# Moving the routing of one token group and the norm of another across a stage boundary in a six-stage transformer kernel

### What does this kernel compute?

```python
x = x + _L1_attn_ref(_layernorm(x), Wq, Wk, Wv, Wo)                # rotary attention
x = x + _L1_ffn_ref(_layernorm(x), nw, nb, wg, inter_w, ...)       # last stage

# in _L1_ffn_ref, S = 4096 tokens, 8 experts, capacity 512:
attn_out = layer_norm(x, nw, nb)
logits   = attn_out @ wg
idx      = argmax(softmax(logits))
mask1    = one_hot(idx, 8)
locations = cumsum(mask1, axis=0) - mask1      # a token's place in its expert, in order of tokens
mask1   *= locations < capacity
# each token's row goes to (expert, place); experts run on 512 rows each; rows come back weighted
out = res_mlp * coef[:, :1] + moe * coef[:, 1:] + x
```

### Which lines change?

After the last turn, the rotary attention now also routes group 6 and takes the moments and the norm of group 7. The last stage keeps the routing of group 7, and adds group 7's gain and offset (`dve_pass`) to the residual stream after the first weights.

```diff
@@ rotary attention, TensorE
                         def last(g):
+                            r = g - 2
                             att.pe_OT(pe, g)
+                            pe.wait_ge(routing.sent_ready, r)
+                            routing.pe_transpose(pe, r)
                             att.pe_y(pe, g, W("b_woT"))
+                            routing.pe_gates(pe, r, bank[0])
+                            routing.pe_rank(pe, r, bank[0])
@@ rotary attention, ScalarE
+                        def last(g):
+                            att.act_copy_OT(act, g)
+                            routing.act_copy(act, g - 2)
@@ rotary attention, VectorE
+                        def last(g):
+                            att.dve_add(dve, g)
+                            dve.wait_ge(att.x_done, g)
+                            routing.dve_moments(dve, g - 1)
+                            routing.dve_choose(dve, g - 2, bank[0])
+                            routing.dve_normalise(dve, g - 1)
+                            routing.dve_assign(dve, g - 2, bank[0])
@@ rotary attention, GpSimd
+                        def last(g):
+                            routing.pool_powers(pool, g - 1)
+                            routing.pool_send(pool, g - 2)
@@ last stage, TensorE
-                        routing.pe_transpose(pe, GROUPS - 2)
+                        routing.pe_transpose(pe, GROUPS - 1)
                         up(0)
-                        routing.pe_gates(pe, GROUPS - 2, bank[1])
+                        routing.pe_gates(pe, GROUPS - 1, bank[1])
                         up(1)
-                        routing.pe_transpose(pe, GROUPS - 1)
-                        routing.pe_rank(pe, GROUPS - 2, bank[1])
+                        routing.pe_rank(pe, GROUPS - 1, bank[1])
                         down(0)
-                        routing.pe_gates(pe, GROUPS - 1, bank[1])
                         up(2)
-                        routing.pe_rank(pe, GROUPS - 1, bank[1])
                         down(1)
                         down(2)
                         transpose_places(0)
@@ last stage, ScalarE
-                        routing.act_copy(act, GROUPS - 2)
+                        routing.act_copy(act, GROUPS - 1)
                         gelu(0)
                         gelu(1)
-                        routing.act_copy(act, GROUPS - 1)
                         gelu(2)
@@ last stage, VectorE
-                        r = GROUPS - 2
-                        routing.dve_moments(dve, r + 1)
-                        routing.dve_choose(dve, r, bank[1])
-                        routing.dve_normalise(dve, r + 1)
-                        routing.dve_assign(dve, r, bank[1])
-                        routing.dve_pass(dve, r + 1)
-                        routing.dve_choose(dve, r + 1, bank[1])
-                        routing.dve_assign(dve, r + 1, bank[1])
+                        routing.dve_choose(dve, GROUPS - 1, bank[1])
+                        routing.dve_assign(dve, GROUPS - 1, bank[1])
                         weights_1()
+                        routing.dve_pass(dve, GROUPS - 1)
                         keep_mlp(0)
@@ last stage, GpSimd
-                        routing.pool_powers(pool, GROUPS - 1)
-                        routing.pool_send(pool, GROUPS - 2)
                         routing.pool_send(pool, GROUPS - 1)
```

More of the change, by code:

```diff
@@ L1962, in front_0 @@
                                 spread_k(g, 0, h)
-                        turns(act, front_0, turn, lambda g: att.act_copy_OT(act, g))
+                        def last(g):
+                            att.act_copy_OT(act, g)
+                            routing.act_copy(act, g - 2)
+                        turns(act, front_0, turn, last)
                     @block.vector
@@ L2033, in turn @@
                             bsteps.end()
-                        turns(dve, front, turn, lambda g: att.dve_add(dve, g))
+                        def last(g):
[5 more added lines that the diff above has]
+                            routing.dve_assign(dve, g - 2, bank[0])
+                        turns(dve, front, turn, last)
                     @block.gpsimd
@@ L2061, in _ @@
                         pool.wait_ge(places_cleared, 16 * (E1 + 1))
-                        turns(pool, first, turn, lambda g: None)
+                        def last(g):
+                            routing.pool_powers(pool, g - 1)
+                            routing.pool_send(pool, g - 2)
+                        turns(pool, first, turn, last)
         def experts_1(routing):
```

### What did one profiled run look like?

How to read it: one execution, slowest core, us unless ns; L and a number is a source line. 1 busy time by engine, 2 the same in 40 slices (tenths; PEclk the granted TensorE clock), 3 DMA queues, 4 the chain that set the end, 5 groups by cost and what they waited for, 6 DMA issues and landing times. The chain is left out here.

```text
span 1106.5 us, 33321 instructions
## 1 busy us (share of the span) xinstructions
PE 914.9 (83%) x14062; PEld 644.2 (58%) x14062; DVE 595.3 (54%) x2091; ACT 420.6 (38%) x742; POOL 231.8 (21%) x281
## 2 busy tenths in 40 slices
PE   5999858774899999999587888768888887887885
PEld 2555536663677777777345555544566666565554
DVE  3445347774566565554456666546677676230024
ACT  2334434441444544443034343424333333443330
POOL 2114011110110001110122312102243443310055
PEclk9899969997899999999678898968888888799998
DMA  7887801113200000000244333000100000213324
GB/s 259 280 300 276 329 22 45 44 44 93 92 1 1 1 1 1 1 1 1 76 138 125 96 91 91 11 21 13 24 23 23 23 23 23 77 58 104 105 72 91
DMA packets 46436, 85.68 MB, mean 77 GB/s; under 512 B 5577, under 2 KB 27337, under 8 KB 45769
## 3 DMA queue, kind: packets, MB, share of 16 engines
q1 hardware_dynamic: 43216, 77.26, 21.7%
q0 software_dynamic: 3072, 6.30, 2.1%
HBM read 68.07 MB, written 8.65 MB: 69 GB/s over the span
## 5 line engine op out<-in xcount | busy, mean ns | idle before, releaser
L1290 PEld LDWEIGHTS bank<-ew,f_hidden 128*128 128x128 f32 x1024 | 124.1, 192 | 29.7 <-issue 29.7
L193 POOL TENSOR_SCALAR variance<-moments 128x4 f32<-128x4 f32 x48 | 10.9, 228 | 597.1 <-DVE moments L172 597.1
L1348 ACT ACTIVATE f_hidden<-bank,small 128x512 f32<-128x512 f32 x128 | 87.2, 687 | 104.0 <-PE bank L1279 103.3
L1290 PE MATMUL bank<-ew,f_hidden 128*128 128x128 f32 x1024 | 124.3, 275 | 0.0
L1279 PE MATMUL bank<-f_zT,ew 128*128 128x512 f32 x256 | 123.6, 606 | 0.0
L1449 DVE SCALAR_TENSOR_TENSOR X<-bank,f_share,X 128x128 f32<-128x128 f32 x256 | 72.0, 344 | 95.6 <-PE bank L1290 95.6
L533 ACT ACTIVATE S<-S 128x512 f32<-128x512 f32 x64 | 40.4, 631 | 147.1 <-DVE S L518 147.1
L495 PE MATMUL bank<-KX,qT 32*32 32x128 f32 x2048 | 84.1, 309 | 3.3 <-issue 3.3
L495 PEld LDWEIGHTS bank<-KX,qT 32*32 32x32 f32 x2048 | 66.6, 121 | 15.9 <-issue 11.4
L514 DVE TENSOR_REDUCE top<-bank 128x16 f32<-128x512 f32 x64 | 44.2, 691 | 48.4 <-PE bank L495 47.2
L2260 ACT ACTIVATE f_hidden<-bank,small 128x512 f32<-128x512 f32 x64 | 43.5, 687 | 61.4 <-PE bank L2198 60.1
(11 more groups left out here) (212 smaller groups left out, 1729.6 us busy)
## 6 DMA issues: line engine op xcount, KB each, us to landing
keysT<-ctxT_dram SPq DMA_DIRECT2D x64, 514.0 KB, 5.2
c_keysN<-ctxN_dram SPq DMA_DIRECT2D x32, 512.0 KB, 5.3
VX<-V SPq DMA_DIRECT2D x64, 72.0 KB, 2.1
f_w<-g_w_dram SPq DMA_DIRECT2D x16, 256.0 KB, 3.5
ew<-f_w_dram SPq DMA_DIRECT2D x2, 1024.0 KB, 11.7
QX<-qT SPq DMA_DIRECT2D x32, 64.0 KB, 2.1
rowspace_dram<-zeros SPq DMA_DIRECT2D x8, 256.0 KB, 2.8
f_places<-rowspace_dram SPq DMA_DIRECT2D x8, 256.0 KB, 3.5
```

The source lines that it names most:

```text
L1290: mm = nc.tensor.matmul(bank[6 + k][:, t * D:(t + 1) * D], hidden[:, e % 4, f, t * P:(t + 1) * P], ew2[:, at:at + D], start=(f == 0), stop ...
L1348: nc.scalar.activation(hidden[:, e % 4, f, :], bank[2 + 2 * (e % 2) + f][:, :], ACT.Gelu, bias=W("f_b1")[:, 2 * e + f:2 * e + f + 1]).then ...
```

### How fast was the old version?

| what | value |
|---|---|
| time, median of 3 runs (lowest to highest) | 1109.41 us (1104.77 to 1114.33) |
| time of the profiled execution | 1108.56 us |
| its span, first to last instruction | 1106.5 us |
| TensorE matmul busy | 914.9 us (83%) |
| VectorE, ScalarE, GpSimd busy | 54%, 38%, 21% |
| 939 to 948 us, around the barrier: TensorE busy, granted clock | 3.21 of 9 us, 0.50 |
| 948 to 980 us, start of the last stage: the same | 28.62 of 32 us, 0.93 |

### What was predicted before the run?

The bound was the hand-over across the barrier: GpSimd's chain and sends before it, TensorE's routing, MLP and the rows' way back after it. The sum was 1109.4 + 11.4 - 5.6 = 1115.2 us; predicted 1115, range 1109 to 1121.

### Faster or slower?

New time over old: 1.0047, so close to no change.

The changed kernel takes 1110.32 us (median of 20 runs) beside 1108.02 us for the kernel before (20 runs). The ratio is 1.0047, with a 95% interval of 1.0024 to 1.0069: slower by about 5.2 us, and by less than 1%. The ratio compares the fast runs alone and leaves out those more than 1.5% above the fastest of their kernel, which is why it is larger than the ratio of the two medians over all runs (1.0021, 2.3 us). The profiled execution has a span of 1112.6 us (1106.5 before).

What follows compares the result with a forecast made beforehand.

Steps and rivals of the forecast that it cites:

- The rotary attention would end later by 11.4 us: End of rotary attention: GpSimd ends at about 956.0, 11.4 us later, after a serial chain behind the add; the barrier waits.
- The add was to slip by 0.4 us: End of rotary attention: the residual add slips 0.4 us to 944.85 behind the extra transposes.
- set about equally by the add and by GpSimd's sends: Rotary attention's end before the change: residual add to 944.45, GpSimd's four sends to 944.66, 3.1 us before the next stage.
- The last stage would get back 5.6 us: Last stage: loses one of two TensorE routing rounds and the wait for returning rows, shortening by about 5.6 us.
- the wait of 3.38 us for the rows from memory: Last stage: TensorE stands 3.38 us before the row transposes; the wait goes because the last sends start earlier.
- some 9 were predicted: Last stage: the last sends start some 9 us earlier after the barrier.
- The round, put at 2.3 us: One routing round on TensorE in the last stage: transposes about 0.5 us, gates 0.8, ranking 1.0.
- the return path would be fast enough to leave TensorE without a wait: Last stage: with earlier sends, TensorE's own work, not the rows' return, sets the start of the row transposes.
- One side step: Barrier: even if it did not wait for the sends, VectorE alone ends 6.4 us later; time about 1110 us.
- The strongest way to slower by over 1%: Last stage gives nothing back, earlier sends meeting its weight loads: 1120.8 us; chance of slower by over 1% 0.16.

### Why was the prediction right?

The prediction was 1115 us from 1109.4, a growth of 0.5%; measured was a ratio of 1.0047 (1.0024 to 1.0069), and medians of 1110.32 and 1108.02 us over 20 runs of each kernel.

- **The rotary attention would end later by 11.4 us.** It put a serial chain behind the last add: statistics, GpSimd's powers, norm, assignment, four sends, then the barrier. From a fixed point in the last turn (the first transpose of the last group's attention output) to the start of the last stage the trace has 7.91 us before and 19.17 after: 11.26 us. Two parts of this step were wrong and changed little. The add was to slip by 0.4 us behind the extra transposes; from the fixed point it started after 3.89 us before and 3.91 after. And the end of the stage was said to be set about equally by the add and by GpSimd's sends. In the kernel before, GpSimd's closing instruction, a drain, ends 2.4 us after VectorE's, so it was GpSimd alone; the sum counted from GpSimd's end to GpSimd's end and so was not hurt.
- **The last stage would get back 5.6 us.** The prediction added the wait of 3.38 us for the rows from memory to one round of routing on TensorE. From the start of the stage to the first transposes of the experts' rows the trace has 31.55 us before and 25.08 after: 6.47 us. The last sends started 9.9 us earlier in the stage (some 9 were predicted). The round, put at 2.3 us, measured about 2.6, and the other 0.5 us came because the first half of the first MLP item ran in 4.57 us instead of 5.06. That 0.5 is luck rather than the change: the same eight matmuls took 4.89 us in the changed kernel with its sends put back, and 4.85 and 6.15 us in two kernels that keep the old order there. That the return path would be fast enough to leave TensorE without a wait held: TensorE is busy for 24.88 of the 25.08 us.
- **The main cause of the slowdown is what now stands alone ahead of the barrier, the sends above all.** With the four sends put back into the last stage, and the rest of the change kept, the kernel took 0.9976 of the time before (0.994 to 1.0012), and that stretch before the barrier went from 19.17 to 11.75 us: the sends cost 7.4 of the 11.26 us. Of these, 4.9 are the four sends themselves, 2.1 GpSimd's wait for the assignment that gives them their addresses, and 0.4 the drain, which ends 2.4 us after a send and 2.0 us after an arithmetic operation. In the last stage the same sends cost next to nothing, since TensorE works beside them: its stretch there was 25.39 us with them and 25.08 without. That the barrier waits for GpSimd's work, whatever it is, was seen by adding three useless powers of 4.87 us on GpSimd alone to the kernel before: the stretch grew by 4.64 us, the time by 0.55%.
- **The parts.** The norm of group 7 moved alone made the kernel slower by 0.49% and shortened nothing. The routing of group 6 moved alone gave 6.1 of the 6.5 us that the last stage gained, and cost 9 us ahead of the barrier; the timed runs put it at 0.75% slower (0.41 to 1.09), more than its profile accounts for.
- **One side step failed.** The prediction said that even without the sends VectorE's chain alone would end 6.4 us later and leave the kernel at about 1110 us. With the sends away the stretch was only 3.84 us longer than before. VectorE did end 6.0 us later than before, near the 6.4 predicted. But the step took VectorE to have set the end before. There it ended 2.4 us ahead of GpSimd's drain; with the sends away it still ended 0.3 us ahead of it, so GpSimd set the end in both.
- **The strongest way to slower by over 1%** was that the last stage would give nothing back, with weight loads meeting the sends. No run showed that: the stretch up to the first transposes of the experts' rows shortened by 6.1 to 6.5 us in each of the three kernels whose last stage has one round of routing.

Each indirect send kept GpSimd busy for 0.95 to 1.11 us, and the next one started 1.26 to 1.41 us after it. The Trainium skill, page "DMA: Bandwidth & Descriptors", section "Specifications", puts the first-byte latency of a DMA issued from GpSimd at about 1 us; no row here shows when the first byte moved. The same page of the Trainium skill, section "Anatomy of one DMA", fits a DMA on this path with 2.0 us and its bytes over 436 GB/s, which for a send of 64 KB is an estimate of 2.15 us; the trace agrees, with 2.22 us in the kernel before from the start of the last send's issue to its landing.

### What carries over to other kernels?

Work that moves across a barrier must be priced on both sides: where it leaves, by what the engine on the path saves; where it arrives, by its full dependent chain, since nothing may lie beside it there. Here 11.3 us of bare chain bought 6.5 us. Cut such a move at its issue: compute the offsets ahead of the barrier, but let GpSimd issue its indirect DMAs behind it, beside matmuls that run anyway. Here that took the slowdown away; that it is faster than not moving at all is not shown (0.9976 of the time before, 0.994 to 1.0012).

### What did the hardware show that was not expected?

- The barrier opens late after GpSimd. After GpSimd's last arithmetic operation the next stage's first work came 2.87 us later with three powers added, 2.89 us with the norm moved alone and 2.88 us with the sends put back; after an indirect send it came 3.12 us later in the kernel before and 3.27 us with the change. The last 0.8 us of it are the same in all six kernels: two rounds of semaphores among the engines, and between them GpSimd's clearing of the stage's semaphores. The rest is GpSimd's drain, which ends 2.0 us after its last arithmetic operation and 2.3 to 2.4 us after its last send; what it waits for so long is not shown. VectorE's drain ends 0.05 us after VectorE's last instruction. So VectorE could end 1.67 us after GpSimd at no cost where the sends were put back, and with 0.3 us to spare.
- TensorE ran at a granted clock of 0.50, the 1.2 GHz level, throughout the stretch ahead of the barrier, in the kernel before, in the changed one and in three of the four others; with the routing moved alone it was 0.60 on average. In the kernel before it was 1.00, the 2.4 GHz level, from 932 to 938 us, with TensorE busy for 2.66 of these 6 us, and 0.54 from 938 us to the stretch. In the stretch itself TensorE was busy for 3.18 of 7.91 us before and for 7.72 of 19.17 us after the change. The six matmuls of one rank took 1.43 us in it, and 0.81 us in the last stage, where the granted clock was 0.94.
